# Two attention layers, 16 batches: the transposes of the softmax matrix moved from TensorE to VectorE and DMA, attention one batch later

## The chip, the cores and the metric

The kernel runs on one core of one Trainium2 chip. The metric is the device time in microseconds (us) of one execution; before the change it is 327.22 us, the median of 3 runs (326.93 to 327.23). All durations below are from one profiled execution of the kernel before.

## What is computed

For each of 16 batches, with `x` and `ctx` of shape 256 x 512 (channels x positions), two layers follow each other. Layer 0 has no softmax, layer 1 has one:

```python
# layer 0 (CI = 128): g, phi from ctx, theta from x
W  = einsum('bnc,bcm->bnm', theta_x, phi_x) / 512
y  = einsum('bnm,bmc->bnc', W, g_x).transpose(0, 2, 1)
x1 = batch_norm(conv1x1(w_w, w_b, y)) + x
# layer 1 (D = 32)
q = einsum('bcn,dc->bnd', x1, Wq) + bq
k = einsum('bcn,dc->bdn', ctx, Wk) + bk
v = einsum('bcn,dc->bdn', ctx, Wv) + bv
attn = softmax(einsum('bnd,bdm->bnm', q, k), axis=2)      # P, 512 x 512 per batch
out  = einsum('bcm,bnm->bcn', v, attn) + x1
```

The last product contracts over `m`, the free dimension of P as it leaves the softmax, so P has to be transposed in between.

## The kernel before

All tensors of a batch lie as 128 partitions by blocks along the free dimension. Products that need more precision than one float32r pass are made of three: a value is split into a high part (rounded by ScalarE) and a low part (the difference), and high x high, high x low and low x high are summed in PSUM (`split_product`, `attend`).

Each engine has its own program. All of them run the same sequence of *slots* (`run_slots`, L210): in the slot of batch b, layer 1 of batch b and layer 0 of batch a = b+1 are worked off side by side. The order inside a slot is written out by hand for every engine; semaphores tie the engines together. One slot before the first and special forms of the first and last ones fill and empty this pipeline; the others are in a loop.

TensorE's order in a common slot (L926 to L936 and `finish`, L890): `scores(b)` writes the four 128 x 512 tiles of q.k into the four banks `s_ps`; four `project_pgv(a, j)` (6 matmuls each) give phi, g and v of batch a; `project_theta(a)` (6); `transpose_probs(b)` (L822), 16 transposes of 128 x 128 blocks of P from SBUF (`probs`) back into the `s_ps` banks; `product_mt(a)` (4); then `attend(b, c, steps)` (L842), 12 matmuls for each half c of the 256 output channels, with `product_t1`, `product_wy` (layer 0 of a), `project_k(a+1)` and `project_q(a)` put between its steps. Attend's accumulators `pv_ps` are also the banks of `project_pgv` 2 and 3, so each waits until the other's contents are saved.

VectorE (L647 to L662): four `row_max`, two `row_inverse` (reciprocals of the row sums), two of the four `normalise` (P in SBUF, in place), four `save_pgv` (two passes each), `save_theta_low`, four `save_pt_low` (the low half of transposed P, L572), `save_t1_low`, `split_high` of ctx, two `save_x1`, `save_out` for each c, `split_x_high`. ScalarE (L436 to L453): four exponentials, four `save_v_high`, the other two `normalise`, `save_theta_high`, four `save_pt_high` (L376, from PSUM), `save_mt`, `save_t1_high`, `save_q`, `save_k`. GpSimd (POOL): `split_low` and `split_x`, the low halves of ctx and x of batch b+2. SyncE (SP) issues all loads (ctx and x of batch b+2), the copies of k to the other three groups of 32 partitions (`spread_k`, L252) and the stores, in one queue.

## Time and profile before

| | |
|---|---|
| median of 3 runs | 327.22 us |
| the profiled execution | 326.25 us |
| its span (first to last instruction) | 324.5 us |
| TensorE matmul busy | 318.3 us, 98% |
| VectorE / ScalarE / GpSimd busy | 70% / 53% / 23% |
| DMA engines busy, mean | 27% (29.5 MB moved) |

How to read it: "PE" is TensorE's matmul row and "PEld" its weight loads, which overlap with it; DVE is VectorE, ACT ScalarE, POOL GpSimd, SPq the DMA-issuing queue of SyncE. Matmuls are pipelined, so two neighbours' durations overlap, and what one costs is the distance from its start to the next one's start. The same is true, less strongly, of DVE and ACT. The span is 1.75 us shorter than the time of that execution, which in turn lies 1.0 us below the median.

### The profile page before, as it was taken

The numbers are of one execution on the slowest core, as the hardware profiler recorded it, in microseconds if no ns is written. First come the engines' busy times: TensorE is split into PE (matmuls) and PEld (weight loads), VectorE is DVE, ScalarE is ACT, GpSimd is POOL, SyncE is SP. The second block draws the span as 40 slices with busy tenths as digits, with TensorE's granted clock in tenths as the row PEclk, the third lists the DMA queues.
The fourth block names the chain that finished last, engine by engine and source line by source line (L and its number), as shares of the span: only waits on it lengthen the run. The fifth ranks groups of instructions, "written<-read, shape, count | busy, mean of one in ns | idle before, by whom it ended". The sixth has DMA issues, their size and how long they took to land.

```text
span 324.5 us, 5912 instructions
## 1 busy us (share of the span) xinstructions
PE 318.3 (98%) x2053; PEld 246.3 (76%) x2053; DVE 227.8 (70%) x464; ACT 171.2 (53%) x429; POOL 74.7 (23%) x35
## 2 busy tenths in 40 slices
PE   7999999999999999999999999999999999999996
PEld 4767687786877878687786877878688786877756
DVE  4778576676758867577676758867577676758673
ACT  5677283644726366283644726366283644826461
POOL 0520504114050220504114050220504114050000
PEclk9999999999999999999999999999999999999999
DMA  7314240503215051140503305051140503301011
GB/s 252 137 42 138 68 153 33 187 0 115 105 41 180 0 171 47 58 160 32 186 0 97 121 34 184 0 157 61 56 162 32 186 0 95 123 32 58 3 66 65
DMA packets 16795, 29.51 MB, mean 91 GB/s; under 512 B 2064, under 2 KB 2832, under 8 KB 16784
## 3 DMA queue, kind: packets, MB, share of 16 engines
q1 hardware_dynamic: 16496, 29.30, 27.2%
q8 instruction: 6, 0.10, 0.1%
q10 hardware_dynamic: 288, 0.07, 0.1%
q14 instruction: 5, 0.04, 0.0%
HBM read 17.83 MB, written 8.39 MB: 81 GB/s over the span
## 4 chain that ended last, share of the span: by engine, by line
PE 93%; DVE 2%; ACT 2%; DMA 2%; SPq 0%; issue 0%
PE pv_ps L857 27%; PE ring_ps L702 25%; PE pv_ps L702 12%; PE s_ps L828 8%; PE s_ps L819 5%; PE ring_ps L780 4%; PE ring_ps L716 2%; PE ring_ps L789 2%; PE s_ps L808 2%; DMA vec<-vectors_dram 1%; PE ring_ps L746 1%; PE pv_ps L874 1%; PE s_ps L874 1%; PE pv_ps L746 1%; DVE negmax L525 1%; DMA k_rep<-k_rep 1%
## 5 line engine op out<-in xcount | busy, mean ns | idle before, releaser
L299 POOL TENSOR_TENSOR ctx_l<-ctx_sb,ctx_h 128x1024 fp32r<-128x1024 f32 x15 | 36.0, 2399 | 194.7 <-DVE ctx_h L469 193.8
L368 ACT ACTIVATE probs<-s_ps,negmax 128x512 f32<-128x512 f32 x64 | 43.7, 695 | 41.2 <-DVE negmax L525 41.2
L857 PE MATMUL pv_ps<-pt_h,v_l 128*128 128x512 f32 x120 | 51.7, 430 | 0.0
L569 DVE SCALAR_TENSOR_TENSOR out_sb<-pv_ps,vec,x 128x512 f32<-128x512 f32 x30 | 22.5, 751 | 37.8 <-PE pv_ps L857 37.8
L857 PE MATMUL pv_ps<-pt_h,v_h 128*128 128x512 f32 x120 | 48.8, 406 | 0.0
L857 PE MATMUL pv_ps<-pt_l,v_h 128*128 128x512 f32 x120 | 47.8, 398 | 0.0
L525 DVE TENSOR_REDUCE negmax<-s_ps 128x1 f32<-128x512 f32 x64 | 39.7, 684 | 6.1 <-PE s_ps L819 6.1
L305 POOL TENSOR_TENSOR x_l<-x_sb,x_h 128x1024 fp32r<-128x1024 f32 x16 | 38.5, 2406 | 22.1 <-DVE x_h L475 22.1
L402 ACT ACTIVATE q_parts<-s_ps,vec 128x128 f32<-128x128 f32 x16 | 5.9, 368 | 62.0 <-PE s_ps L808 62.0
L575 DVE TENSOR_TENSOR pt_l<-s_ps,pt_h 128x512 fp32r<-128x512 f32 x60 | 37.1, 681 | 0.2 <-ACT pt_h L379 0.2
L379 ACT CAST pt_h<-s_ps 128x512 fp32r<-128x512 f32 x60 | 30.6, 602 | 0.2 <-PE s_ps L828 0.2
L828 PE MATMUL s_ps<-pack_a,probs 128*128 128x128 f32 x240 | 28.6, 272 | 0.0
L828 PEld LDWEIGHTS s_ps<-pack_a,probs 128*128 128x128 f32 x240 | 27.1, 141 | 1.9
L561 DVE SCALAR_TENSOR_TENSOR x<-ring_ps,bn_shift,x_sb 128x512 f32<-128x512 f32 x32 | 22.8, 749 | 8.2 <-PE ring_ps L702 8.2
L857 PEld LDWEIGHTS pv_ps<-pt_h,v_l 128*128 128x128 f32 x120 | 22.6, 188 | 7.3 <-issue 3.5
L857 PEld LDWEIGHTS pv_ps<-pt_l,v_h 128*128 128x128 f32 x120 | 22.6, 188 | 4.8 <-issue 0.2
L857 PEld LDWEIGHTS pv_ps<-pt_h,v_h 128*128 128x128 f32 x120 | 22.6, 188 | 4.7
L538 DVE TENSOR_TENSOR phig<-pv_ps,pack_a 128x256 f32<-128x256 f32 x32 | 13.4, 420 | 14.9 <-ACT v_h L363 14.8
L373 ACT ACTIVATE probs<-probs,rowinv 128x512 f32<-128x512 f32 x32 | 21.4, 716 | 3.0 <-DVE rowinv L529 3.0
L358 ACT ACTIVATE k_rep<-ring_ps,vec 32x128 f32<-32x128 f32 x60 | 21.4, 357 | 1.2
L702 PE MATMUL ring_ps<-pgv_wh,ctx_h 128*128 128x512 f32 x60 | 20.3, 419 | 0.0
L702 PEld LDWEIGHTS ring_ps<-pgv_wh,ctx_h 128*128 128x128 f32 x60 | 10.2, 189 | 12.8 <-issue 11.4
(131 smaller groups left out, 583.6 us busy)
## 6 DMA issues: line engine op xcount, KB each, us to landing
x_sb<-x_dram SPq DMA_DIRECT2D x16, 512.0 KB, 4.5
ctx_sb<-ctx_dram SPq DMA_DIRECT2D x15, 512.0 KB, 3.7
out_dram<-out_sb SPq DMA_DIRECT2D x30, 256.0 KB, 2.1
k_rep<-k_rep SPq DMA_DIRECT2D x48, 64.0 KB, 2.0
ctx_sb<-ctx_dram SPq DMA_DIRECT2D x2, 256.0 KB, 3.2
pgv_raw<-w_pgv_dram SPq DMA_DIRECT2D x2, 256.0 KB, 4.0
out_dram<-out_sb SPq DMA_DIRECT2D x4, 128.0 KB, 1.7
pack_b<-w_pack_b_dram SPq DMA_DIRECT2D x1, 256.0 KB, 4.8
```

The costliest lines, as they stand in the source:

```text
L299: nc.gpsimd.tensor_tensor(ctx_l[b.parity][:], ctx_sb[b.parity][:], ctx_h[b.parity][:].bitcast(F32), ALU.subtract).then_inc(ctx_l_done, 1)
L305: nc.gpsimd.tensor_tensor(x_l[:], x_sb[a.parity][:], x_h[:].bitcast(F32), ALU.subtract).then_inc(x_l_done, 1)
L358: nc.scalar.activation(k_rep[a.parity][0:D, g * P:(g + 1) * P], k_bank(a)[rows, 0:P], ACT.Identity, bias=vec[rows, COL_BK:COL_BK + 1]).the ...
L368: nc.scalar.activation(probs[:, j, :], s_ps[j][:], ACT.Exp, bias=negmax[:, j:j + 1], accum_out=rowsum[:, j:j + 1]).then_inc(exp_done, 1)
L379: nc.scalar.copy(pt_h[:, i, :], s_ps[i][:]).then_inc(pth_saved, 1)
L525: nc.vector.tensor_reduce(negmax[:, j:j + 1], s_ps[j][:], AX_X, ALU.max, negate=True).then_inc(negmax_done, 1)
L561: nc.vector.scalar_tensor_tensor(x1[a.parity][:, c, :], bank(f"wy{c}")[:], bn_shift[:, c:c + 1], x_sb[a.parity][:, c, :], ALU.add, ALU.add ...
L569: nc.vector.scalar_tensor_tensor(out_sb[b.parity][:, c, :], pv_ps[c][:], vec[:, COL_BV + c:COL_BV + c + 1], x1[b.parity][:, c, :], ALU.add ...
L575: nc.vector.tensor_tensor(pt_l[:, i, :], s_ps[i][:], pt_h[:, i, :].bitcast(F32), ALU.subtract).then_inc(ptl_saved, 1)
L702: last = nc.tensor.matmul(dst, stationary[i], moving[j], start=(n == 0 and m == 0), stop=(n == 2 and m == len(pairs) - 1))
L828: done = nc.tensor.transpose(s_ps[i][:, j * P:(j + 1) * P], probs[:, j, i * P:(i + 1) * P], ident)
L857: last = nc.tensor.matmul(pv_ps[c][:], v[p][:, i, c * P:(c + 1) * P], pt[:, i, :], start=(step == 0), stop=(step == 3 * NT - 1))
```

## The change

P is no longer transposed by TensorE. ScalarE and VectorE normalise the softmax tiles where they are, in the PSUM banks `s_ps`. VectorE then transposes every 32 x 32 block of a tile from PSUM into an SBUF buffer `turned` (`turn`, one instruction of 128 x 512 per tile). A 32 x 32 transpose leaves a block in its own group of 32 partitions, so the groups ("quadrants") are exchanged by DMA: one write of all of `turned` (1 MB) into a DRAM buffer `bounce`, and after it has landed four reads of 256 KB, each into the 32 partitions of one quadrant of `pt_raw` (`move_quadrants`). From `pt_raw` in SBUF, ScalarE makes the high half `pt_h` and GpSimd, which did not do this before, the low half `pt_l`. The columns of `x1` are read in another order for q, so that the blocks end up in place.

Attention then lies one slot further back: in the slot of b, TensorE attends for d = b-1. For this `pt_raw`, `pt_h`, `pt_l`, `phig` are doubled and `x1`, `v_h`, `v_l` tripled, and the loop holds six slots and runs twice. ScalarE takes over `split_high` and `split_x_high` (1024 columns each) from VectorE. The first slot has no attention; it makes `project_pgv` 2 and 3 of batch 2 instead. The last slot holds all 24 matmuls of attention 14 ahead of its own batch, and the last batch is still transposed by TensorE as before, in halves; two warming matmuls (`KEEP_WARM`) are gone. The new waits: DVE's first `turn` of a slot waits until the last batch's quadrants have moved; ACT's first `save_pt_high(d)` too; `scores` waits for the last batch's `turn`; SP waits for the write of `bounce`, between the write and the reads.

The core of the diff:

```diff
+        turned = sb("turned", [P, QUADS, NT, NT, BLOCK])
+        pt_raw = [sb(f"pt_raw{p}", [P, QUADS, NT, NT * BLOCK]) for p in range(2)]
+        bounce = [nc.dram_tensor(f"bounce{p}", [P, QUADS, NT * NT * BLOCK], F32, kind="Internal").ap() for p in range(2)]
 # SyncE
+            def move_quadrants(b):
+                sp.wait_ge(turned_done, count(b, NT, NT))
+                if is_at_least(b, 2):
+                    sp.wait_ge(pth_saved, count(b.plus(-2), NT, NT))
+                    sp.wait_ge(ptl_saved, count(b.plus(-2), NT, NT))
+                sp.dma_start(bounce[b.parity], turned[:].rearrange("p m i j n -> p m (i j n)")
+                             ).then_inc(bounced[b.parity], 16)
+                sp.wait_ge(bounced[b.parity], (b.pair() + 1) * 16)
+                for m in range(QUADS):
+                    sp.dma_start(pt_raw[b.parity][m * BLOCK:(m + 1) * BLOCK].rearrange("p q i n -> p q (i n)"),
+                                 bounce[b.parity][:, m].rearrange("(q p) n -> p q n", q=QUADS)
+                                 ).then_inc(pt_moved[b.parity], 16)
...
+            def slot(b):
+                if is_slot(b, -1):
                     spread_k(b.plus(1))
+                    load_ctx(b.plus(3))
+                    load_x(b.plus(3))
                     spread_k(b.plus(2))
...
+                    if is_at_most(b, B - 3) and not is_slot(b, 0):
+                        load_ctx(b.plus(2))
+                        load_x(b.plus(2))
+                    move_quadrants(b)
+                    if is_at_most(b, B - 3):
                         spread_k(b.plus(2))
+                    if is_at_least(b, 1):
+                        store(b.plus(-1))
 # GpSimd
+            def save_pt_low(d):
+                for i in range(NT):
+                    pool.wait_ge(pth_saved, count(d, NT, i + 1))
+                    nc.gpsimd.tensor_tensor(pt_l[d.parity][:, i, :].rearrange("p (q n) -> p q n", q=QUADS), raw_tile(d, i),
+                                            pt_h[d.parity][:, i, :].bitcast(F32).rearrange("p (q n) -> p q n", q=QUADS),
+                                            ALU.subtract).then_inc(ptl_saved, 1)
 # ScalarE, common slot
                     exponential(b, 0)
                     exponential(b, 1)
                     save_v_high(a, 0)
                     exponential(b, 2)
                     exponential(b, 3)
                     save_v_high(a, 1)
+                    save_pt_high(d, 0)
+                    save_v_high(a, 2)
                     normalise(b, 2)
+                    save_pt_high(d, 1)
+                    save_v_high(a, 3)
                     normalise(b, 3)
+                    save_pt_high(d, 2)
                     save_theta_high(a)
+                    save_pt_high(d, 3)
                     save_mt(a)
                     save_t1_high(a)
+                    if is_at_most(b, B - 3):
+                        split_high(b.plus(2))
+                        split_x_high(b.plus(2))
                     save_q(a)
...
 # VectorE
+            def turn(b, j):
+                dve.wait_ge((probs_done_dve, probs_done_act)[j // 2], count(b, 2, j % 2 + 1))
+                if j == 0 and is_at_least(b, 1):
+                    dve.wait_ge(pt_moved[b.plus(-1).parity], (b.plus(-1).pair() + 1) * (16 * QUADS))
+                nc.vector.transpose(turned[:, :, :, j, :].rearrange("p m i n -> p i m n"),
+                                    s_ps[j][:].rearrange("p (i m n) -> p i m n", i=NT, m=QUADS)).then_inc(turned_done, 1)
...
+                    for j in range(NT):
+                        row_max(b, j)
+                    save_pgv(a, 0)
+                    row_inverse(b, 0)
+                    normalise(b, 0)
+                    normalise(b, 1)
+                    save_pgv(a, 1)
+                    row_inverse(b, 1)
+                    turn(b, 0)
+                    save_pgv(a, 2)
+                    turn(b, 1)
+                    save_pgv(a, 3)
+                    save_theta_low(a)
+                    turn(b, 2)
+                    turn(b, 3)
+                    save_t1_low(a)
+                    save_out(d, 0)
+                    for c in range(CK):
+                        save_x1(a, c)
+                    save_out(d, 1)
 # TensorE, last slot and common slot
+                elif is_slot(b, B - 1):
                     scores(b)
+                    attend(d, 0, range(3 * NT))
+                    attend(d, 1, range(0, 6))
                     transpose_probs_half(b, 0)
+                    attend(d, 1, range(6, 3 * NT))
                     attend_half(b, 0, 0)
...
+                else:
+                    scores(b)
+                    for j in sorted(pgv_order(a)[-2:]) if is_early(a) else range(NT):
+                        project_pgv(a, j)
+                    project_theta(a)
+                    attend(d, 0, range(0, 4))
+                    product_mt(a)
+                    attend(d, 0, range(4, 7))
+                    product_t1(a)
+                    attend(d, 0, range(7, 3 * NT))
+                    product_wy(a, 0)
+                    product_wy(a, 1)
+                    attend(d, 1, range(0, 1))
+                    if is_at_most(b, B - 3):
+                        project_k(a.plus(1))
+                    attend(d, 1, range(1, 5))
+                    project_q(a)
+                    attend(d, 1, range(5, 3 * NT))
```

## Rows read from the trace of the kernel before

**Rows 1.** The page, part 1: busy us (share), instructions.
```profile
PE 318.3 (98%) x2053; PEld 246.3 (76%) x2053; DVE 227.8 (70%) x464; ACT 171.2 (53%) x429; POOL 74.7 (23%) x35
```

**Rows 2.** The page, part 4: chain that ended last, by engine.
```profile
PE 93%; DVE 2%; ACT 2%; DMA 2%; SPq 0%; issue 0%
```

**Rows 3.** Windows by slot (0, 6, 14, 15): busy (instructions), clock, DMA share, GB/s.
```profile
20.70:38.30 17.60, 17.00 (x115) 12.96 (x115) 11.82 (x23) 10.73 (x28) 4.81 (x2) 1.00 0.27 88
155.29:174.79 19.50, 19.50 (x127) 15.23 (x126) 13.90 (x28) 10.19 (x26) 4.84 (x3) 1.00 0.28 91
291.80:308.50 16.70, 16.70 (x100) 12.63 (x99) 12.12 (x26) 8.87 (x22) 0.00 (x0) 1.00 0.10 29
308.50:324.50 16.00, 12.52 (x86) 10.01 (x85) 9.32 (x18) 6.17 (x14) 0.00 (x0) 1.00 0.19 66
```

**Rows 4.** Timeline of a slot, TensorE: start, us, engine, line, operation.
```profile
153.10 0.40 PE L857 MATMUL pv_ps<-pt_h,v_h 128*128 128x512 f32 x1
154.97 0.40 PE L857 MATMUL pv_ps<-pt_l,v_h 128*128 128x512 f32 x1
156.37 0.73 PE L702 MATMUL ring_ps<-pgv_wh,ctx_h 128*128 128x512 f32 x2
163.20 1.90 PEld L828 LDWEIGHTS s_ps<-pack_a,probs 128*128 128x128 f32 x16
165.07 0.97 PEld L780 LDWEIGHTS ring_ps<-phig 128*128 128x128 f32 x8
```

**Rows 5.** Timeline, VectorE.
```profile
12.42 0.74 DVE L541 TENSOR_TENSOR v_l<-pv_ps,v_h 128x256 fp32r<-128x256 f32 x2
156.45 2.48 DVE L525 TENSOR_REDUCE negmax<-s_ps 128x1 f32<-128x512 f32 x4 [0.30 <-PE s_ps L819]
164.36 0.75 DVE L554 SCALAR_TENSOR_TENSOR theta_l<-ring_ps,vec,theta_h 128x512 fp32r<-128x512 f32 x1 [0.62 <-ACT theta_h L388]
```

**Rows 6.** Timeline, ScalarE.
```profile
157.85 0.68 ACT L368 ACTIVATE probs<-s_ps,negmax 128x512 f32<-128x512 f32 x1
158.52 0.37 ACT L363 CAST v_h<-ring_ps 128x256 fp32r<-128x256 f32 x1
158.77 0.71 ACT L368 ACTIVATE probs<-s_ps,negmax 128x512 f32<-128x512 f32 x1
164.22 2.04 ACT L379 CAST pt_h<-s_ps 128x512 fp32r<-128x512 f32 x4
```

**Rows 7.** Groups by form: count, busy us, mean ns, idle before them and releaser.
```profile
L351 ACT CAST ctx_h<-ctx_sb 128x1024 fp32r<-128x1024 f32 x1 | 1.1, 1062 | 0.0
L299 POOL TENSOR_TENSOR ctx_l<-ctx_sb,ctx_h 128x1024 fp32r<-128x1024 f32 x15 | 36.0, 2399 | 194.7 <-DVE ctx_h L469 193.8 <-ACT ctx_h L351 0.9
L686 PE MATMUL ring_ps<-warm 128*128 128x512 bf16 x9 | 3.8, 603 | 1.2 <-DVE warm L504 1.2
L941 PE MATMUL ring_ps<-warm 128*128 128x512 bf16 x2 | 0.6, 384 | 0.0
```

**Rows 8.** The page, part 6: DMA issues, KB each, median us to landing.
```profile
ctx_sb<-ctx_dram SPq DMA_DIRECT2D x15, 512.0 KB, 3.7
out_dram<-out_sb SPq DMA_DIRECT2D x30, 256.0 KB, 2.1
```

**Rows 9.** Windows with k spread (first), with loads of ctx and x (second).
```profile
155.40:156.40 1.00, 1.00 (x9) 0.24 (x9) 0.75 (x1) 0.00 (x0) 0.00 (x0) 1.00 0.38 94
159.40:160.40 1.00, 1.00 (x6) 0.80 (x5) 1.00 (x4) 1.00 (x5) 0.00 (x0) 1.00 1.06 410
```

**Rows 10.** Timeline, SyncE's queue: spreads of k (the first includes waiting).
```profile
17.02 6.71 SPq L257 DMA_DIRECT2D k_rep<-k_rep  x6
154.46 1.79 SPq L257 DMA_DIRECT2D k_rep<-k_rep  x3
```

**Rows 11.** Timeline, TensorE: first attend of the last batch's halves.
```profile
314.45 0.36 PE L874 MATMUL pv_ps<-pt_h,v_h 128*128 128x256 f32 x1 [0.55 <-ACT pt_h L384]
```

More of the change, by code:

```diff
@@ L93, in theta_bank @@
         def theta_bank(a):
-            return pv_ps[0] if is_second(a) else bank("theta")
+            return bank("theta")
         def mt_bank(a):
@@ L403, in save_q, with slot @@
                                      bias=vec[:, COL_BQ:COL_BQ + 1]).then_inc(q_saved, 1)
-            def slot(b, layer0, layer1):
-                a = b.plus(1)
-                if not layer1:
+            def slot(b):
+                a, d = b.plus(1), b.plus(-1)
+                if is_slot(b, -1):
                     for j in pgv_order(a):
@@ L420, in slot @@
                     save_k(a.plus(1))
-                elif is_second(a):
+                elif is_slot(b, 0):
+                    split_high(b.plus(2))
+                    exponential(b, 0)
+                    exponential(b, 1)
+                    save_v_high(a, 0)
+                    save_v_high(a, 1)
+                    exponential(b, 2)
+                    exponential(b, 3)
+                    save_theta_high(a)
+                    normalise(b, 2)
+                    normalise(b, 3)
+                    save_mt(a)
+                    save_v_high(a.plus(1), 2)
+                    save_t1_high(a)
+                    split_x_high(b.plus(2))
+                    save_v_high(a.plus(1), 3)
+                    save_q(a)
+                    save_k(a.plus(1))
+                elif is_slot(b, 1):
                     exponential(b, 0)
@@ L639, in slot @@
                     normalise(b, 1)
[L640 removed]
+                    save_pgv(a, 1)
                     row_inverse(b, 1)
[L642 removed]
                     save_theta_low(a)
[L644 to L647 removed]
                     for j in range(NT):
[L649 to L663 removed]
+                        turn(b, j)
+                    save_t1_low(a)
+                    save_out(d, 0)
+                    for c in range(CK):
+                        save_x1(a, c)
+                    save_out(d, 1)
+                elif is_slot(b, B - 1):
                     for j in range(NT):
@@ L669, in slot @@
                     row_inverse(b, 1)
-                    save_out(b.plus(-1), 1)
+                    save_out(d, 0)
                     save_pt_low_half(b, 0)
-                    save_out_half(b, 0, 0)
+                    save_out(d, 1)
                     save_pt_low_half(b, 1)
-                    save_out_half(b, 0, 1)
-                    save_out_half(b, 1, 0)
-                    save_out_half(b, 1, 1)
+                    for h in range(2):
+                        for c in range(CK):
+                            save_out_half(b, h, c)
+                else:
+                    for j in range(NT):
+                        row_max(b, j)
+                    save_pgv(a, 0)
+                    row_inverse(b, 0)
+                    normalise(b, 0)
+                    normalise(b, 1)
+                    save_pgv(a, 1)
+                    row_inverse(b, 1)
+                    turn(b, 0)
+                    save_pgv(a, 2)
+                    turn(b, 1)
+                    save_pgv(a, 3)
+                    save_theta_low(a)
+                    turn(b, 2)
+                    turn(b, 3)
+                    save_t1_low(a)
+                    save_out(d, 0)
+                    for c in range(CK):
+                        save_x1(a, c)
+                    save_out(d, 1)
             run_slots(dve, slot)
```

390 lines of the change are left out of this document (178 added, 212 removed).

## The prediction

> **What bounds the kernel now.** First the busy shares [rows 1]: TensorE 98%, the next engine 70%. Then the chain that ended last [rows 2]: 93% of it is TensorE. Then windows by slot [rows 3]: in a common slot of 19.50 us TensorE has no idle time, VectorE has 5.6 us of it, ScalarE 9.3, GpSimd 14.7, and the DMA engines are 28% busy. The 13 slots 1 to 13 take 19.50 us each. Slot 0 begins at 20.7 and takes 17.6, slot 14 takes 16.7, slot 15 16.0; 20.7 + 17.6 + 13 x 19.5 + 16.7 + 16.0 = 324.5, the span. So what leaves TensorE's queue shortens a slot one for one, until another chain takes over.
>
> **Removed from TensorE.** The weight loads of the 16 transposes begin at 163.20 and those of the next product at 165.07 [rows 4]: 1.87 us a slot, 15 slots, 28.0 us. A pure TensorE slot would be 17.63. That would make 296 us of span; the rest of this text is about how much of the 28 comes back as waits.
>
> **A common slot, step by step**, counted from its first score matmul. Distances start to start: attend matmul 0.234 (1.87 for 8) [rows 4]; row_max 0.60 (four in 2.48, the last 0.69 long), a 256-column VectorE pass 0.33, a three-operand 512 pass 0.67 [rows 5]; exponential 0.67, save_v_high 0.25, a 512-column high half 0.48 from PSUM [rows 6], taken as 0.52 from SBUF; a normalise in PSUM as an exponential on ScalarE, as a row_max on VectorE. The unknowns: *turn*, one VectorE pass over 512 PSUM columns, has no row. Low end 0.60, the row_max; high end 1.2, if reading in and out don't overlap. I take 0.60, since like row_max it reads each column once. Low half on GpSimd: 2.40 for 1024 columns [rows 7], so 1.2 for 512; between 1.1 and 1.5 for the cut-up pattern.
> - ScalarE: exponentials 1.9 to 4.8 as now, first save_pt_high 5.1, normalise 2 at 6.6 (behind VectorE's row_inverse 1), pt_high 1 at 7.25, normalise 3 at 8.0, pt_high 2 at 8.7, theta_high 9.2, pt_high 3 at 9.8, mt 10.3 to 10.6.
> - VectorE: row_max 1.2, save_pgv 0 at 3.65, normalise 4.5 to 5.7, save_pgv 1, turn 0 at 6.6, save_pgv 2, turn 1 at 7.8, save_pgv 3 until 9.1, theta_low when theta_high is there, 9.95 to 10.7, turn 2 and 3 until 11.9, t1_low until 12.3.
> - TensorE: scores 1.1, pgv until 6.6, theta until 8.15 (156.37 to 163.20 is now the same stretch [rows 4]), attend 0 to 3 until 9.1, mt waits 0.1 for save_pgv 3 and ends at 10.0, attend 4 to 6 until 10.7, t1 waits 0.05 for mt and theta_low, attend 7 to 11 until 12.3 (its last low half comes from GpSimd at 11.7), wy until 13.7, then k, q and attend as now.
>
> Stalls of about 0.2 to 0.3: I take a slot at 17.9. ScalarE's two new 1024-column passes (1.06 each [rows 7]) lie at 11.7 to 13.8, where it waits for q now; behind them GpSimd's ctx and x low halves end at 17.6, before its next low half of P at 5.7 of the next slot. VectorE loses the four low halves (2.48), which turn replaces, and both 1024-column splits. So neither is the bound by load.
>
> **The exchange through DRAM**, cost hidden or not. SP's write goes out at 12.0. W, issue to landing: 256 KB take 2.1 [rows 8], and 768 KB more at about 400 GB/s [rows 9] 2.0: 4.1 is the low end, four stores one after the other, 8.4, the high end. I take 4.2, since loads of this form run near that rate. SP stands in the wait for it; behind it are queued the reads, the spread of k, the stores and the next loads, all needed 5 us or more later. R: four issues of 0.6 (three spreads take 1.79 [rows 10]). Each read fills 32 partitions, as the spread does: 94 GB/s at a share of 0.38 [rows 9], so about 247 GB/s when the engines are full; 1.05 MB in 4.25, plus 1.5 for issue and landing: 5.8. Low end 4.1, at the loads' rate; high end 10.6, if it runs at the bare 94 to 115 GB/s of the spread. W + R with hand-overs: 10.3. It is hidden up to W + R = 11.7: quadrants are in use from 5.8 of the next slot on (pt_high 0 can start that late before normalise 2 is late, turn 0 is at 6.6), and 17.9 + 5.8 - 12.0 = 11.7. Beyond it a loop closes: turn 0 waits for the quadrants, and the next write for turn 3; the slot becomes 6.2 + W + R, one for one. The Trainium skill (SBUF — State Buffer, Door 1: the DMA port swizzle) says that 32 partitions lie on 8 of the 16 DMA ports, which at its 27 GB/s a port would make the reads 4.8 in place of 4.25 and both ends of the kernel together about 1 us longer; the spread's row agrees in kind.
>
> **Start.** Slot 0: ScalarE now begins with the high half of ctx 2, loaded behind the spread of k (issued from 17.0 [rows 10], 1.8 long, plus 3.7 [rows 8]: landed 22.6). The first exponential moves from 22.6 to 23.65. Along the same recurrence VectorE ends turn 3 at 32.7, then has two save_pgv before save_x1 at 34.0 to 35.4; TensorE, out of work at 33.3, gets k at 34.8, q at 35.5, and slot 1 begins at 36.7, not 38.3, with 24 attend matmuls pushed on and 12 of pgv drawn in. Quadrants 0 land at 43.0, 6.3 into slot 1: attend starts about 1.7 late, and mt's and theta's chain ends as in a common slot: 17.9 although 2.8 of work are gone.
>
> **End.** Slot 14 keeps all of its attend now: 16.7 - 1.87 + 11 x 0.234 = 17.4. Quadrants 14 come at 12.0 + 10.3 - 17.4 = 4.9 of slot 15; pt_high 0 until 5.5, and then GpSimd paces attend: low halves at 6.7, 8.6, 9.8, 11.0. Attend (14, 0) ends at 11.3, six more at 12.7, transposes 0.9, six more: 15.0. From there it is the present tail, 324.5 - 314.45 = 10.05 [rows 11]: slot 15 is 25.0 long, not 16.0. And TensorE waits from 1.1 to 5.5 and again after it: its clock was granted in full all through [rows 3], but the very first matmuls run at 603 ns against 384 for the same ones at the end [rows 7], so a cold level is there. Slot 15's some 16 us of matmuls at half speed would cost up to 16, nothing at full; most of the stretch is paced by GpSimd anyway, so I put 1. The Trainium skill (TensorE: Matmul & The Clock Gate, Part 1: The HAM clock gate) has the array fall from 2.4 to 1.2 GHz after an idle stretch; by it the fall is likely here, and nothing before the change shows one.
>
> **Sum:** 36.7 + 17.9 + 12 x 17.9 + 17.4 + 25.0 + 1 = 312.8 of span; + 1.75 around it = 314.5 against the profiled 326.25. The median lies 1.0 above that: **315.4 us**, 3.6% faster. Of 28.0 saved, 3 go at slot 0, 3 at slot 1, 3.5 in common slots, 7 at the end.
>
> **Rivals.**
> - *The exchange becomes the loop* (slower). Each us beyond 11.7 costs 13 common slots and both ends, 15 us; it decides at 12.5, where the gain is gone. At the 94 to 115 GB/s end, R = 10.6 and W + R = 15.1: 315.4 + 15 x 3.4 = 366. For it: a write to DRAM that a read waits for is nowhere in the trace. Against: loads reach 410 GB/s, and nothing else is in the queue then. 0.13 beyond 12.5.
> - *turn costs 1.2*: save_pgv 3 comes 1.2 later, so does mt, and with turn 2 and 3 the slot is 19.2: 315.4 + 14 x 1.3 + 2 = 336. The Trainium skill (Vector Engine (DVE) Microarchitecture Reference, 3.8) has the transpose "sustain one element per cycle per lane", which speaks for the low end; no row shows it. 0.06.
> - *Waits between engines eat more*, though still faster: a half us more a slot at mt, t1 and x1 (TensorE now has four other engines' results due within 0.2 us of need), 322. For it: the slack at four points is under 0.2. 0.18.
> - *All hidden, ends cheaper*: 17.65 a slot, no cold clock, W + R = 9: 309. 0.12.
> - *It doesn't do what it says* (a quadrant is awaited longer by an order I misread, no gain), 327. 0.03.
> - The forecast, 312 to 319: 0.48.
>
> The bounds 309 to 330 leave out the slow ends of the first two rivals (0.14) and half of the fast one (0.06). A difference under 0.2% (0.65 us) can't be told from none here. Faster 0.79, same 0.02, slower 0.19.
>
> **What would show it.** Right: scores every 17.7 to 18.1 us; no transposes of P but the last batch's; VectorE's first turn not waiting for a DMA in common slots; a wait of 3 to 5 us on pt_high early in slot 15 and of 3 in all in slot 0. Wrong: turn over 0.8 us; the write above 5 or the last read above 7 us to landing; turn 0 or pt_high 0 released by pt_raw's DMA in every slot; a granted clock below 1 in common slots.

## The result and the profile after

The changed kernel takes 325.2 us (median of 7 runs, 323.77 to 325.81), the kernel before 326.93 (7 runs, 326.5 to 327.23): a ratio of 0.9938, 95% interval 0.9913 to 0.9963. It is 0.6% faster, where 3.6% was forecast. The profiled execution took 325.81 us, with a span of 324.0; it lies 0.6 above the median, where the forecast put the profiled one 1.0 below. In one later execution of the kernel before and in one of the last version below, the mean granted clock was 0.85 and the times were 353.03 and 328.96 us; the ratios leave these two out.

The page of the changed kernel, parts 1 and 4 (busy time by engine; chain that ended last, by engine), to be read against [rows 1] and [rows 2]:

```profile
PE 305.8 (94%) x1811; PEld 219.6 (68%) x1811; DVE 219.1 (68%) x436; ACT 197.5 (61%) x457; POOL 150.5 (46%) x95
PE 65%; DVE 15%; DMA 8%; issue 4%; ACT 4%; SPq 2%; POOL 1%; DVEq 0%
```

Windows by slot of the changed kernel: slots 1, 7 and 15 (us, busy time of PE, PEld, DVE, ACT, POOL with counts, granted clock, DMA share, GB/s), as [rows 3]:

```profile
38.10:59.17 21.07, 17.70 (x99) 12.27 (x99) 11.17 (x21) 12.66 (x30) 9.78 (x6) 0.92 0.72 199
151.30:169.78 18.48, 18.42 (x112) 13.20 (x111) 13.26 (x26) 12.12 (x29) 9.88 (x6) 1.00 0.70 220
297.89:324.00 26.11, 17.72 (x97) 13.60 (x96) 10.10 (x19) 8.35 (x18) 5.03 (x4) 0.87 0.34 98
```

TensorE lost 12.5 us of busy time for 242 matmul records fewer. The chain that ended last now runs through VectorE and the DMA as well. A common slot is 18.43 us on average (12 of them, 59.17 to 280.32), 1.07 less than the 19.50 before, not 1.6. Slot 15 grew from 16.0 to 26.1 with the clock down to 0.87, and slot 1 is 21.07 long, the one slot far off the forecast. Against the forecast's 312.8 of span: the start of slot 0 +1.25 (21.95 for 20.7), slot 0 +0.15 (16.15), slot 1 +3.2, twelve common slots +6.35, slot 14 +0.2 (17.57), slot 15 +0.1 (with the 1.0 for its clock): together 11.2. So two terms carry most of the miss, slot 1 and 0.53 in each common slot.

In the kernel before, TensorE's transposes took 1.74 us from start to the next product's start, and mt 0.82:

```profile
163.44 1.91 PE L828 MATMUL s_ps<-pack_a,probs 128*128 128x128 f32 x16
165.18 1.06 PE L780 MATMUL ring_ps<-phig 128*128 128x128 f32 x8
166.00 0.48 PE L857 MATMUL pv_ps<-pt_h,v_h 128*128 128x512 f32 x1
```

The same part of a common slot in the changed kernel, and its end with k and q (start, us, line, operation; L909 is mt, L845 k, L937 q):

```profile
160.14 0.39 PE L978 MATMUL pv_ps<-pt_h,v_h 128*128 128x512 f32 x1
160.57 1.16 PE L909 MATMUL ring_ps<-phig 128*128 128x128 f32 x8
161.49 0.48 PE L978 MATMUL pv_ps<-pt_h,v_l 128*128 128x512 f32 x1
...
165.26 0.40 PE L978 MATMUL pv_ps<-pt_h,v_h 128*128 128x512 f32 x1
165.68 0.64 PE L845 MATMUL ring_ps<-ctx_sb,vec 128*32 128x128 f32 x16
166.25 0.50 PE L978 MATMUL pv_ps<-pt_h,v_l 128*128 128x512 f32 x1
167.06 0.39 PE L978 MATMUL pv_ps<-pt_h,v_l 128*128 128x512 f32 x1
167.38 0.65 PE L937 MATMUL s_ps<-x,vec 128*32 128x128 f32 x16
167.95 0.50 PE L978 MATMUL pv_ps<-pt_l,v_h 128*128 128x512 f32 x1
```

Attend's starts stand 0.23 apart, but 0.43 before mt, 0.42 before k and 0.32 before q. mt takes 0.92, k 0.57, q 0.57 to the next start. The busy time of 18.42 in 18.48 hides this. Short waits show in TensorE's weight loads, here in the waits of PEld over 60 to 270 (us in all, times, longest): ahead of mt and of k in the changed kernel, and ahead of k in the kernel before:

```profile
PEld ring_ps L909 <- DVE v_l L660: 5.1, 11, 0.5
PEld ring_ps L845 <- DVE x L680: 4.6, 11, 0.5
PEld ring_ps L716 <- DVE x L561: 4.0, 11, 0.4
```

The wait ahead of mt is new, 0.46 us each time in the weight loads, of which about 0.2 reaches the matmuls. The one ahead of k was there before and grew by 0.05 only.

The exchange: timeline of SyncE's queue in slots 0 and 1, of ScalarE's first high half and TensorE's first attend product (start, us, what it waited for):

```profile
34.33 0.35 SPq L301 DMA_DIRECT2D bounce<-turned  x1
38.20 1.76 SPq L305 DMA_DIRECT2D pt_raw<-bounce  x4
45.88 0.62 ACT L459 CAST pt_h<-pt_raw 128x512 fp32r<-128x512 f32 x1 [2.57 <-DMA pt_raw<-bounce]
46.64 0.47 PE L978 MATMUL pv_ps<-pt_h,v_h 128*128 128x512 f32 x1 [2.38 <-ACT pt_h L459]
```

The write, W, takes 3.87 from its issue to that of the reads (38.20 - 34.33; forecast 4.2), the reads, R, 7.7 to the first high half (45.88 - 38.20; forecast 5.8).

### The profile page after: what moved, and what is told of

It reads as the page before. It is cut to its first block, busy times and chain, and to the rows that moved or that the text cites. A ratio compares the mean times of both kernels' runs of the same rounds, so it can differ in the third digit from the quotient of the medians.

```text
span 324.0 us, 5552 instructions
## 1 busy us (share of the span) xinstructions
PE 305.8 (94%) x1811; PEld 219.6 (68%) x1811; DVE 219.1 (68%) x436; ACT 197.5 (61%) x457; POOL 150.5 (46%) x95
## 4 chain that ended last, share of the span: by engine, by line
PE 65%; DVE 15%; DMA 8%; issue 4%; ACT 4%; SPq 2%; POOL 1%; DVEq 0%
PE pv_ps L978 24%; PE ring_ps L831 15%; PE pv_ps L831 6%; PE ring_ps L909 5%; DVE negmax L636 5%; PE s_ps L950 4%; DMA pt_raw<-bounce 4%; DVE phig L657 3%; DVE v_l L660 3%; PE ring_ps L845 2%; DMA bounce<-turned 2%; PE s_ps L937 2%; DVE turned L652 2%; PE ring_ps L918 2%; PE ring_ps L875 1%
## 5 line engine op out<-in xcount | busy, mean ns | idle before, releaser
L375 POOL TENSOR_TENSOR pt_l<-pt_raw,pt_h 128x512 fp32r<-128x512 f32 x60 | 76.7, 1290 | 121.0 <-ACT pt_h L459 120.0
L448 ACT ACTIVATE s_ps<-s_ps,negmax 128x512 f32<-128x512 f32 x60 | 39.9, 667 | 24.7 <-DVE negmax L636 24.7
L978 PE MATMUL pv_ps<-pt_h,v_l 128*128 128x512 f32 x120 | 53.8, 449 | 0.0
L978 PE MATMUL pv_ps<-pt_l,v_h 128*128 128x512 f32 x120 | 50.7, 423 | 0.8 <-POOL pt_l L375 0.6
L459 ACT CAST pt_h<-pt_raw 128x512 fp32r<-128x512 f32 x60 | 37.3, 627 | 6.4 <-DMA pt_raw<-bounce 6.4
L652 DVE STREAM_TRANSPOSE turned<-s_ps 128x512 f32<-128x512 f32 x60 | 40.2, 692 | 0.0
L453 ACT ACTIVATE s_ps<-s_ps,rowinv 128x512 f32<-128x512 f32 x30 | 19.9, 667 | 6.8 <-DVE rowinv L640 6.8
L645 DVE TENSOR_SCALAR s_ps<-s_ps,rowinv 128x512 f32<-128x512 f32 x30 | 21.3, 755 | 0.5
L673 DVE SCALAR_TENSOR_TENSOR theta_l<-ring_ps,vec,theta_h 128x512 fp32r<-128x512 f32 x16 | 12.0, 751 | 12.6 <-ACT theta_h L469 12.6
L909 PEld LDWEIGHTS ring_ps<-phig 128*128 128x128 f32 x120 | 15.6, 200 | 6.1 <-DVE v_l L660 6.0
```

Source lines behind the costliest of these rows:

```text
L375: nc.gpsimd.tensor_tensor(pt_l[d.parity][:, i, :].rearrange("p (q n) -> p q n", q=QUADS), raw_tile(d, i), pt_h[d.parity][:, i, :].bitcast( ...
L448: nc.scalar.activation(softmax_home(b, j), s_ps[j][:], ACT.Exp, bias=negmax[:, j:j + 1], accum_out=rowsum[:, j:j + 1]).then_inc(exp_done, 1)
L459: nc.scalar.copy(pt_h[d.parity][:, i, :].rearrange("p (q n) -> p q n", q=QUADS), raw_tile(d, i)).then_inc(pth_saved, 1)
L652: nc.vector.transpose(turned[:, :, :, j, :].rearrange("p m i n -> p i m n"), s_ps[j][:].rearrange("p (i m n) -> p i m n", i=NT, m=QUADS)). ...
L909: last = nc.tensor.matmul(mt_bank(a)[:, 0:CI], phig[a.parity][:, j, CI:PG], phig[a.parity][:, j, 0:CI], start=(j == 0), stop=(j == NT - 1))
L978: last = nc.tensor.matmul(pv_ps[c][:], v[third][:, i, c * P:(c + 1) * P], pt[p][:, i, :], start=(step == 0), stop=(step == 3 * NT - 1))
```

## The experiments

All ratios are to the kernel before, run on the same chip. Four slot lengths recur: 19.50 before, 18.43 after, 21.07 in slot 1 and 26.11 in slot 15.

### What the removed transposes are worth by themselves

```diff
 # kernel before; no transpose_probs(b) in slots 0 to 14
-nc.scalar.copy(pt_h[:, i, :], s_ps[i][:])
+nc.scalar.copy(pt_h[:, i, :], probs[:, i, :])   # pt_l likewise
```

This kernel leaves the transposition out of the computation in 15 batches.

> Change: the kernel before, with the transposes of P by TensorE left out in batches 0 to 14: high and low halves of P are taken from the normalised P in SBUF as it stands, so the transpose is left out of the computation; no VectorE turn, no exchange, no other order of the work. It prices the removal alone. Theory A (the 1.74 us between the score side's last product and the next one are TensorE's time and come back, less what the waits that now have 1.7 us less cover take: mt for VectorE's save_pgv 3, t1 for theta's low half, as seen in the changed kernel): common slots 18.0 to 18.4 us instead of 19.5, the whole 308 to 312 us. Rival B (nothing waits): 17.75 us, the whole 302 us. Rival C (ScalarE's and VectorE's work on P, which cannot start before normalise, was what the transposes' time hid): 19 us and more, the whole over 319 us.

Measured: 323.4 us, ratio 0.9898 (0.9881 to 0.9915). Its common slots are 19.25 long: rival C. TensorE's timeline behind theta in one of them, and VectorE's and ScalarE's:

```profile
162.14 1.16 PE L781 MATMUL ring_ps<-phig 128*128 128x128 f32 x8 [0.19 <-DVE v_l L542]
165.06 0.67 PE L790 MATMUL ring_ps<-ww,mt 128*128 128x256 f32 x2 [0.21 <-ACT mt L394]
163.38 2.49 DVE L576 TENSOR_TENSOR pt_l<-probs,pt_h 128x512 fp32r<-128x512 f32 x4
162.58 2.17 ACT L380 CAST pt_h<-probs 128x512 fp32r<-128x512 f32 x4
```

From theta's last product (161.32) to t1 (165.06) it takes 3.74; before, 4.05 (162.97 to 167.02), with 1.74 of transposes in it. Attend follows the low halves 0.62 apart and t1 waits for mt's copy, which stands behind four high halves on ScalarE. So in the old order, with attention in the slot of its own batch, the transposes cost 0.25 us a slot, not 1.74: while they ran, the copies and halves behind them got ready. The prediction's sentence that what leaves TensorE's queue shortens a slot one for one holds only "until another chain takes over", and in the old order that is nearly at once.

### Order without turn

```diff
-turn(b, j) ... move_quadrants(b) ... GpSimd save_pt_low(d)
+transpose_probs(b) behind product_mt(a); pt_h, pt_l of b from s_ps in slot b
```

> Change: one part of the change undone: P is turned by TensorE's 16 transposes again (behind mt, with the high halves from PSUM on ScalarE and the low halves on VectorE), nothing goes through DRAM and GpSimd takes no low halves of P, but attention stays one batch later, with the split order of attend, mt, t1, k and q of the changed kernel. With the runs that left the transposes out (one batch behind 19.25 a slot, two batches behind 18.42) and the kernel before (19.50) it fills the table of order against transposes. Theory A (TensorE is never idle in the kernel before, so a later attention gives nothing as long as the transposes stay; the islands of k and mt only cost): common slots of 19.9 to 20.2 us, the whole 328 to 334. Rival B (the later attention is worth 0.8 us a slot by itself, as it is without the transposes): common slots of 18.7 to 19.0, the whole 315 to 320.

Measured: 341.89 us, ratio 1.0464 (1.0448 to 1.048). Windows of a common slot, and of the stretch behind the loop's return to its beginning:

```profile
223.40:243.22 19.82, 19.82 (x128) 15.14 (x127) 12.78 (x26) 12.38 (x29) 4.76 (x2) 1.00 0.27 90
178.39:203.49 25.10, 23.62 (x127) 16.64 (x127) 12.26 (x25) 12.33 (x28) 4.75 (x2) 0.86 0.20 70
```

TensorE's timeline at the loop's return:

```profile
178.39 1.64 PE L905 MATMUL s_ps<-k_rep,q_parts 32*128 32x512 f32 x4 [1.59 <-issue]
181.47 2.17 PE L905 MATMUL s_ps<-k_rep,q_parts 32*128 32x512 f32 x4 [1.45 <-issue]
```

Theory A holds for the slots: 19.82 to 19.93. The whole is worse than expected, by the ends (slot 0 18.31, slot 1 18.22) and by about 7 us at the loop's return, where TensorE waits twice for nothing that the profile shows and its granted clock falls from 1.00 to 0.50 meanwhile; what holds it there stays open. The table of common slots is now full: transposes and old order 19.50; none, old order 19.25; transposes, new order 19.87; none, new order 18.43. Neither half of the change gives much; together they give 1.07. The four kernels differ in more than these two things (who makes the low halves, where the high halves are read from, which engine splits ctx and x), so the table compares orders as they were built, not two switches alone.

### What the exchange costs

```diff
-nc.vector.transpose(turned[...], ...); write and four reads
+nc.vector.transpose(pt_raw[b.parity][...], ...); none
```

This kernel leaves the exchange of the quadrants out of the computation.

> Change: the changed kernel without the exchange through DRAM: turn writes straight into the buffer that the high and low halves read (two of them), and no write and no read is issued; the quadrants are left unexchanged, so this part of the computation is left out. My theory (the exchange is exposed only where nothing covers it: 2.4 us of wait in slot 1, 5.5 in slot 15, with the clock behind each): slots 2 to 13 stay 18.4 us, slot 1 becomes 18.4 to 18.7 (from 21.1), slot 15 22.5 to 23.5 (from 26.1), the whole 318 to 320 us. Rival (the exchange also holds up the common slots, by the loads and the spread of k that stand behind it or by the quadrants coming just late): common slots 17.9 us, as I had forecast them, and the whole 311 to 313 us.

Measured: 319.82 us, ratio 0.9794 (0.976 to 0.9828). Windows of slots 1, 7 and 15:

```profile
37.27:55.40 18.13, 16.54 (x98) 10.75 (x98) 11.15 (x21) 12.54 (x30) 9.79 (x6) 1.00 0.20 70
147.53:166.00 18.47, 18.41 (x112) 13.17 (x111) 13.26 (x26) 12.00 (x29) 9.86 (x6) 1.00 0.29 97
294.14:318.30 24.16, 17.70 (x97) 13.87 (x96) 11.01 (x19) 8.23 (x18) 5.21 (x4) 0.86 0.15 55
```

Without any exchange the common slots keep their length (18.43 on average in both): there it is hidden in full, and the 0.53 has another cause. The exchange costs 2.9 in slot 1 and 2.0 in slot 15, about 5 us of 325.

```diff
+sp.dma_start(bounce2[b.parity], turned...)   # and the reads wait for both
```

> Change: the changed kernel with each batch's write to DRAM issued twice, the second to a second buffer that nobody reads; the reads wait for both. The write, now 3.9 us, should take 6.0 to 7.8 (at 400 GB/s to twice as long). It doubles W and nothing else. Theory A, my formula (the loop turn 0 - write - reads - turn 0 closes at slot = 6.2 + W + R once that exceeds the rest; R now 7.6): with W = 6.3 a common slot of 20.1 us instead of 18.4, slots 1 and 15 2.4 us longer each: the whole 348 to 352 us; the first turn of a slot and the first high half are then released by the quadrants' DMA in every slot. Rival B (there is more slack than the formula says, the DMA is a side matter): common slots below 19 us, only the ends longer, the whole 330 to 333 us.

Measured: 355.02 us, ratio 1.0871 (1.0851 to 1.089). SyncE's queue and VectorE's first turn in one slot:

```profile
216.66 0.34 SPq L302 DMA_DIRECT2D bounce<-turned  x1
223.05 1.74 SPq L308 DMA_DIRECT2D pt_raw<-bounce  x4
230.66 0.72 DVE L655 STREAM_TRANSPOSE turned<-s_ps 128x512 f32<-128x512 f32 x1 [1.01 <-DMA pt_raw<-bounce]
236.56 0.34 SPq L302 DMA_DIRECT2D bounce<-turned  x1
```

W 6.39, R 7.61, turn 0 to the next write 5.90: 19.90, the distance of the two writes. Theory A holds; the forecast's loop, slot = 6.2 + W + R, is right to 0.3 us. The whole lies 3 us above the expected range: two slots took 21.9 and 23.3 us, from 118.8 and from 159.6.

### The 0.53 us in a common slot

```diff
-attend(d, 1, range(0, 1)); project_k(a.plus(1)); attend(d, 1, range(1, 5)); project_q(a)
+attend(d, 1, range(0, 5)); project_k(a.plus(1)); project_q(a)
```

> Change: the changed kernel with TensorE's order k - four attend matmuls - q turned into four attend matmuls - k - q, as the kernel before has it. Theory (k's full-precision products, alone between attend's, cost a start and an end of their own: k to the next attend 0.57 and q to the next attend 0.57 us, against 1.01 for the two together before, and 0.08 of waiting for x1 is covered by four matmuls more): 0.2 to 0.3 us less in each of 13 slots, a slot of 18.15 to 18.25 us, the whole 3 to 4 less than the changed kernel's 325.2: 321 to 322.5. Rival (k's copies on ScalarE and the spread of k through the DMA queue now come 1 us later and the scores wait for them): slots of 18.4 or more, the whole 325 or above, with scores released by k_rep's DMA.

Measured: 321.05 us, ratio 0.9815 (0.9797 to 0.9833). A common slot is 18.05 long:

```profile
76.27:94.31 18.04, 17.99 (x111) 13.32 (x110) 13.26 (x26) 12.09 (x29) 9.87 (x6) 1.00 0.70 215
```

TensorE's timeline around k and q:

```profile
145.37 0.39 PE L978 MATMUL pv_ps<-pt_h,v_l 128*128 128x512 f32 x1
145.69 0.65 PE L845 MATMUL ring_ps<-ctx_sb,vec 128*32 128x128 f32 x16
146.15 0.62 PE L937 MATMUL s_ps<-x,vec 128*32 128x128 f32 x16
146.70 0.50 PE L978 MATMUL pv_ps<-pt_l,v_h 128*128 128x512 f32 x1
```

From the attend product ahead of k to the one behind q it takes 1.33. In the changed kernel k took 0.99 so (165.26 to 166.25) and q 0.89 (167.06 to 167.95), 1.88 in all, of which one attend pitch of 0.23 more is attend's own: 0.32 saved at the edges of the two groups, and 0.38 in the slot. That is more than the 0.2 to 0.3 expected, and over the common slots the largest single piece of the miss.

```diff
 # VectorE                                # ScalarE
-turn(b, 1); save_pgv(a, 3)                -save_pt_high(d, 1); save_v_high(a, 3)
+save_pgv(a, 3); turn(b, 1)                +save_v_high(a, 3); save_pt_high(d, 1)
```

> Change: the changed kernel with VectorE's save_pgv 3 ahead of its turn 1, and ScalarE's save_v_high 3 ahead of its save_pt_high 1, in the common slots. Theory (mt waits 0.2 us for save_pgv 3, for which nothing but the place behind turn 1 is to blame; and a product that waits also starts and ends more slowly, 0.91 instead of 0.82): 0.2 to 0.3 us less in each of 12 slots, the whole 322 to 323. Rival (t1, which waits next, for the low half of theta and for mt's copy, takes the gain: it hangs on theta_high, not on mt): slots of 18.35 to 18.45, the whole within 1 us of 325.2.

Measured: 325.05 us, ratio 0.9926 (0.9898 to 0.9955). The common slots fall to 18.35 on average, by 0.08; without the one of 18.58, which follows a write of 4.8 us, to 18.33, by 0.10. mt no longer waits (it starts 0.24 behind the attend product before it, 160.95 and 160.71, not 0.43), but t1 waits for theta's low half, 4.0 us in 11 slots where it was 1.1 in 7. That is the rival, in the main. Slot 1, which this edit doesn't touch, took 22.47 in this execution, 1.4 more than in the changed kernel's, and so hides the gain in the whole:

```profile
37.59:60.06 22.47, 19.00 (x98) 13.34 (x98) 11.17 (x21) 12.63 (x30) 9.77 (x6) 0.85 0.72 196
```

The granted clock is 0.85 over this slot, 0.92 over slot 1 of the changed kernel. At 0.50 it stayed for nearly 7 us here (0.50 from 47.0 to 53.7) and for a little over 3 there (0.50 from 48.1 to 51.4).

### The ends

```diff
+22 small matmuls after scores in slot 15, 8 before attend in slot 1
```

> Change: the changed kernel with 22 small-format matmuls into a free bank after the scores of slot 15 (about 4.8 us at 0.22 each, inside the 5.5 us in which TensorE waits for the quadrants) and 8 before attend in slot 1 (inside its 2.4 us wait). Both keep TensorE at work while it waits; nothing else changes. Theory A (the fall of the granted clock costs what it shows): all 13 attend matmuls that stand 0.43 us apart from 304.5 on, and the half-speed stretch of slot 1, come back: 2.5 to 3.5 us less, about 322 us whole. Theory B (in slot 15 GpSimd's four low halves, the last of them ending at 310.06, set the pace of attend; the clock costs only the last 0.4 to 0.6 us there, and 0.8 in slot 1): 1.0 to 1.5 us less, about 324 us. No change at all: attend in slot 1 is paced by others too.

Measured: 325.49 us (10 runs), ratio 0.9955 (0.9938 to 0.9971), no difference from the changed kernel. In its profiled execution the clock is 1.00 in both slots:

```profile
37.35:57.63 20.28, 18.23 (x105) 11.38 (x106) 11.14 (x21) 12.56 (x30) 9.80 (x6) 1.00 0.71 198
296.46:322.30 25.84, 20.50 (x118) 14.07 (x118) 10.09 (x19) 8.35 (x18) 5.04 (x4) 1.00 0.33 97
```

Slot 1 is 0.8 shorter and slot 15 0.27: theory A is out. At full clock slot 15 is nearly as long, as theory B says, by which GpSimd's low halves pace it. These 1.1 us don't show in the median. Of the ten executions two had a mean clock of 1.00 (324.1 and 324.24 us), three 0.994 or 0.995 (324.38 to 325.7) and five 0.989 (325.33 to 326.21), against 0.984 to 0.989 in the changed kernel's seven (323.77 to 325.81). So the fill does not hold the clock every time, and how much it gives on average stays open.

```diff
+slot 14: P in SBUF, 16 transposes behind mt, halves from s_ps; no exchange for batch 14
```

> Change: the changed kernel with batch 14 turned as in the kernel before: P normalised in SBUF, 16 TensorE transposes in slot 14 after mt, halves from PSUM, no exchange for it; batches 0 to 13 keep VectorE's turn and the exchange. Theory (at the end nothing covers the exchange and GpSimd's low halves; TensorE idles 5.5 us in slot 15 and then runs at their pace and at half clock): slot 14 grows by 1.74 to 2.2 us, from 17.57 to 19.3 to 19.8, slot 15 falls from 26.1 to 18.5 to 20 (16.0 before, and 13 attend matmuls of 0.234 that now lie in it): 4 to 6 us less, the whole 319 to 321. Rival (slot 15 is set by the softmax of batch 15 and its halves, which the waiting only filled): slot 15 24 us or more, the whole 325 to 327.

Here, and in the next run, the columns of batch 14 come out in another order than asked; the work is the same. Measured: 317.27 us, ratio 0.9703 (0.9687 to 0.972). Slots 14 and 15:

```profile
280.04:299.11 19.07, 19.07 (x112) 14.83 (x111) 12.81 (x26) 10.99 (x27) 5.12 (x4) 1.00 0.36 91
299.11:316.30 17.19, 14.44 (x97) 12.32 (x96) 9.99 (x19) 6.19 (x14) 0.00 (x0) 1.00 0.22 77
```

1.5 is paid in slot 14 and 8.9 gained in slot 15; the whole is nearly 2 us below the expected range, since both slots came out shorter than expected. The exchange and GpSimd's halves have cover in the middle of the kernel and none at its end.

### Together, and what then bounds

> Change: the three edits together: k next to q, save_pgv 3 ahead of turn 1, batch 14 turned by TensorE. Theory (each stall was its own, none hides another): the sum of the three, common slots of 17.9 to 18.1 us, the whole 311 to 314. Rival (the stalls stand in for each other: the chain theta - theta_high - theta_low - t1 - t1_high - wy - x1 sets the slot once mt and k no longer wait): common slots 18.25 or more, the whole 317 to 320.

Measured: 313.5 us, ratio 0.9576 (0.9549 to 0.9603), with common slots of 17.88 to 17.96, the forecast's 17.9, but four of 18.4 to 18.8. The stalls were each their own: none hid another.

```diff
+nc.tensor.transpose(s_ps[i] viewed (q j n), block j, ...)   # batch 14's columns in order
+8 small matmuls in slot 1
```

> Change: k next to q, save_pgv 3 ahead of turn 1, batch 14 turned by TensorE (with its columns put back in order as the transposes write them), and 8 small matmuls that keep TensorE at work in slot 1's wait; the exchange as in the changed kernel. Expected: common slots 17.9 to 18.0, but 18.4 to 18.8 in those where the first high half waits over 1 us for the quadrants, since W + R of 11.6 stands at the bound of 11.7 that my formula gives for a slot of 17.9; the whole 312 to 314. If the exchange has no part in it: 17.93 in every slot, 310 to 311.

Measured: 312.73 us, ratio 0.9567 (0.9552 to 0.9581). Nine of the twelve common slots take 17.88 to 17.96; one of the three late ones:

```profile
147.23:167.03 19.80, 18.26 (x111) 13.29 (x110) 13.57 (x26) 11.92 (x29) 9.79 (x6) 1.00 0.65 198
```

The timeline of that exchange:

```profile
141.22 0.34 SPq L305 DMA_DIRECT2D bounce<-turned  x1
147.32 1.76 SPq L309 DMA_DIRECT2D pt_raw<-bounce  x4
155.07 0.62 ACT L464 CAST pt_h<-pt_raw 128x512 fp32r<-128x512 f32 x1 [2.56 <-DMA pt_raw<-bounce]
```

This write took 6.1 (the usual one 3.87), R 7.75: W + R = 13.85, 2.1 above the 11.7 of the formula, and the slot is 1.9 too long. The two others, of 18.49 and 18.09, follow writes of 4.9 and 4.6. The bound of the exchange, 0.1 away at W + R = 11.6, is real once the other stalls are gone.

```diff
-four reads, each of one target quadrant into 32 partitions
+four reads, each of one source quadrant into all 128 partitions
```

> Change: the changed kernel with its four reads cut the other way: each takes the blocks of one source quadrant for all 128 partitions (256 KB, runs of 2 KB as before) instead of all blocks for 32 partitions. Same bytes, same count of reads, same write. Theory A (32 destination partitions at a time is what holds the DMA engines at a share of 1.05 and 199 to 230 GB/s, while the write, over 128 partitions, runs at 401 to 459): the reads take 4.5 to 5.5 us from the first issue to the last landing instead of 7.6; common slots stay 18.4, slot 1 and slot 15 become 2 to 2.5 us shorter each: the whole 320 to 322. Rival B (reading from DRAM in 2 KB runs, or reading what was just written, is the limit, whatever the partitions): reads of 7 us and more, the whole 324.5 to 326.

> Change: the same as the run before it, with the four reads cut by source quadrant over all 128 partitions. Theory A (partitions at a time set the reads' rate): R falls by 2 to 3 us, no high half waits for the quadrants in common slots, 17.9 in each of them, slot 1 2 to 2.5 shorter: the whole 307.5 to 310. Rival B (the rate is the same either way): as the run before, 312 to 314.

Measured: 418.09 us (1.2793) and 409.45 us (1.2517). Neither theory: the reads took about 14 us (ScalarE's first high half waits until 52.12), at a DMA share well below full:

```profile
44.00:46.00 2.00, 0.00 (x0) 0.00 (x0) 0.06 (x1) 0.00 (x0) 0.00 (x0) 1.00 0.40 118
50.00:52.00 2.00, 0.00 (x0) 0.00 (x0) 0.00 (x0) 0.00 (x0) 0.00 (x0) 0.50 0.26 94
```

A share of 0.26 to 0.40 while everybody waits would fit a few of the 16 DMA engines carrying the reads; the profile doesn't tell the engines apart. The source's outermost dimension was 4 here; I suspect that, and no run isolates it. The edit changed two things at once and tells nothing on partitions.

```diff
-write [p, m, n]; reads of 32 partitions
+4 writes of 32 partitions each; 4 reads, each of one contiguous 256 KB into 128
```

> Change: the changed kernel with the buffer in DRAM laid out by source quadrant, then target quadrant, then row. The write becomes four, each out of 32 partitions; each of the four reads takes one contiguous stretch of 256 KB into all 128 partitions (outermost dimension 128). Bytes, counts and run lengths of 2 KB on the SBUF side are as before, except for three issues more at the write. Theory A (a transfer with 32 partitions on its SBUF side runs at about 215 GB/s, one with 128 at 400 and more): the reads fall from 7.6 to 4.0 to 5.0 us, the write rises from 3.9 to 6.5 to 7.5; the sum and the time stay within 3 us of the changed kernel's 325.2. Rival B (reading what is scattered, or reading from DRAM by itself, is slow): the write stays near 3.9 to 5, and the reads stay at 7 if it is reading by itself (325 to 328), or fall to 4.5 if it is the scatter (319 to 321). Rival C (few pieces in the outermost dimension load few DMA engines, as in the run with reads over all partitions at a share of 0.3): the write, whose outermost dimension is 32, slows, the reads do not.

Measured: 330.85 us, ratio 1.0104 (1.0071 to 1.0138). W is 6.14 (223.21 to 229.35; 3.87 in the changed kernel), R 6.3 (229.35 to 235.69; 7.7). Windows of a write and of its reads here:

```profile
225.00:227.00 2.00, 2.00 (x23) 1.19 (x21) 1.13 (x2) 0.09 (x1) 2.00 (x2) 1.00 0.96 201
231.00:233.00 2.00, 2.00 (x10) 1.64 (x9) 2.00 (x4) 1.44 (x5) 0.00 (x0) 1.00 0.98 315
```

and of a write and of reads in the changed kernel:

```profile
238.00:240.00 2.00, 1.98 (x23) 1.18 (x22) 1.95 (x3) 0.89 (x1) 1.99 (x1) 1.00 0.97 401
244.00:246.00 2.00, 2.00 (x14) 1.23 (x7) 1.63 (x4) 0.56 (x1) 0.00 (x0) 1.00 1.07 216
```

At a full share that is 201 GB/s out of 32 partitions against 401 out of 128, and 216 into 32 against 315 into 128. The write's pair has a second difference, which the expectation overlooked: the changed kernel's write moves in packets of 8 KB, the four writes here in packets of 2 KB. But the loads of the kernel before, in packets of 2 KB into 128 partitions, ran at 410 GB/s [rows 9], and one such packet took 84 ns there, 156 ns in the write window here and 146 ns in the changed kernel's reads (242 to 246). So for the rate theory A stands, shown for the reads and likely for the write. The Trainium skill (SBUF — State Buffer, Door 1: the DMA port swizzle) has 32 partitions on 8 of the 16 ports, at 27 GB/s each, which makes an estimate of 216 GB/s; the measured 201 and 216 agree. But R fell by 1.4 only, not to 4 or 5, and the whole lies 5.7 us above the changed kernel's 325.2, not within 3. The spread of k is under way at the same time as the reads; the rest is not taken apart here.

```diff
+rows 0 and 1 of P written behind turn 1, rows 2 and 3 behind turn 3
```

> Change: the run e11_best_mt (k next to q, save_pgv 3 ahead of turn 1, batch 14 by TensorE, small matmuls in slot 1), with the write cut in two: rows 0 and 1 of P go out behind turn 1, rows 2 and 3 behind turn 3 (runs of 1 KB; reads as before). About 3 us lie between the two, so only half a write stands behind turn 3: W from there 2.3 to 2.8 instead of 3.9. Theory (the late quadrants made the slots of 18.5 and 19.8 in e11_best_mt, and slot 1's wait): 17.9 in every common slot, slot 1 about 1.2 shorter, the whole 309 to 311. Rival (the wait is for a loaded DMA queue, in which the first half write only pushes the loads of ctx and x back, or x1 and k arrive later): 312 to 314.

Measured: 312.09 us (median of five), ratio 0.9545 (0.9529 to 0.956), against 0.9567 (0.9552 to 0.9581) with the write in one piece: a gain of 0.6 us, and the two intervals overlap. W from turn 3 fell to 3.2 or 3.3 in most batches, not to 2.5; slot 1 is 0.7 shorter, and two late slots of 18.9 and 18.7 remain, behind second writes of 5.2 and 5.0 us. The result lies in the rival's range, 312 to 314, and not in the expected 309 to 311. It is the fastest version, 4.5% faster than the kernel before, but not clearly faster than the one with the write in one piece.

## Why the prediction was right in kind and wrong in size

The direction was right. Two steps of the sum failed: "then k, q and attend as now", and with it a common slot of 17.9, which measured 18.43; and slot 1, put at "17.9 although 2.8 of work are gone", which measured 21.07. They carry 9.5 of the 11.2 us by which the span is off.

- *What bounds, and the 28.0 us removed.* The transposes' price was read from the weight loads, 1.87 [rows 4]; from the matmuls' starts it is 1.74 (163.44 to 165.18). In the old order the removal by itself gives 0.25 a slot, so the statement "one for one" would have misled. But the sum does not rest on it: it takes the slot from the new order, engine by engine.
- *A common slot of 17.9.* Mis-sized by 0.53. The forecast took "k, q and attend as now", though the diff puts four attend matmuls between k and q, and mt between attend's. Of the 0.53, 0.38 is k away from q by the run that undid it, and 0.08 to 0.10 the wait of mt (the forecast had 0.1 for it, the trace 0.2, with a slower mt). With k and save_pgv 3 put right together the slot is 17.93, as forecast. That each of the other terms was right is not shown by this: one of them, the transposes' price, was 0.13 too high.
- *Turn.* The 60 turns take 692 ns each on average and follow each other in 0.60 to 0.63; forecast 0.60. None waited for the DMA, as foreseen. Low halves on GpSimd 1.29, inside 1.1 to 1.5; high halves from SBUF 0.63 long.
- *W and R.* W 3.87 for 4.2; R 7.7 for 5.8. The rate was forecast at 247 GB/s from the spread's row [rows 9]; it is 213 to 216, which makes 4.9 of the 1.05 MB instead of 4.25. The reads share the engines with the spread of k and the next loads: 1.45 MB moved in the 7.68 us from 38.20 on, and 44 GB/s only in their first 1.5. The sum, 11.6 for 10.3, just fits under 11.7.
- *Slot 1, +3.2.* The forecast had attend 1.7 late, with quadrants landing 6.3 into the slot, and said that it would be 17.9 all the same. They landed 7.8 into it. TensorE waits 2.4 there, then 0.56 for the first low half, and runs at a clock of 0.5 for three us, a price that the sum did not have in this slot; the run with small matmuls, at full clock, has the slot 0.8 shorter. Without the exchange the slot takes 18.13, so 2.9 of the 3.2 are the exchange's.
- *Start, +1.25.* 0.8 of it is this execution's: four products took from 5.35 to 7.17, and from 5.43 to 6.44 in the run with small matmuls, whose start is the same and which has slot 0 at 21.13. That is about half speed, though the granted clock reads 1.00 there, so the cause stays open. The other 0.4 is the change's; the other kernels made from it begin slot 0 at 20.89 to 21.75.
- *End.* 43.7 for slots 14 and 15, forecast 43.4, by the steps named: quadrants 5.9 into slot 15 (303.75) instead of 4.9, GpSimd's pace, and the low clock (0.27 by the run that removed it, for 1).
- *The nearest rival* is "waits between engines eat more" (322, chance 0.18). Its half us a slot is what was measured, but in the main by luck: 0.38 of it is where k stands in TensorE's own queue, and only about 0.1 is a wait at mt. Its price lacked slot 1.
- *The signs named beforehand.* The scores came every 18.43 us, not every 17.7 to 18.1, and the last quadrant landed 7.7 after the first read was issued. The turn, the write and the clock in common slots gave no sign of being wrong.

## What to carry to other kernels

Work taken off the bounding engine is worth what the trace shows behind it: before counting it one for one, follow the products that stood behind it and ask whether their operands would be there that much earlier. Where a long transfer is hidden in the steady loop, price the first and the last iteration apart; doing the last batch the old way gave 8 us here, more than the whole change had. And after moving small products between others, count the edges: k's plain 32-bit products, set alone among attend's, cost 0.38 us a slot more here than next to q's, which no busy share shows.

## What the runs showed of the hardware that I had not expected

- A transfer with 32 partitions on its SBUF side moved 201 to 216 GB/s at a full DMA share, in both directions, one with 128 partitions 401 (write, in packets of 8 KB), 315 (reads, among other traffic) and 410 (loads). The share alone does not tell the two apart: it was 0.96 to 1.07 in all of them.
- Reads whose source had 4 as its outermost dimension took about 14 us for 1 MB at shares of 0.26 to 0.40, twice as long as the same bytes cut otherwise (7.7 and 6.3). That the dimension is the cause is not shown.
- The write of 1 MB took 3.86 to 3.89 us in most batches, but 4.4 to 6.1 in two or three batches between 105 and 165 us, in each of seven kernels with a single write (the changed one and the six with its exchange in one write and its reads by target quadrant). In the one of 6.1 its last packets come late, with a share of 0.05 over the last 2.1 us. No run says why.
- After 2.4 us of waiting in slot 1 the granted clock fell from 2.4 to 1.2 GHz (1.00 to 0.50), and came back after 3 us in one execution and after nearly 7 in another, with TensorE busy for 3.30 of 3.30 and for 6.18 of 6.70 us of these stretches.
